# The late projections' rests on GpSimd, an earlier load of the third unit, and table loads ahead of their use

## The chip, the cores and the metric

The kernel runs on one core of a Trainium2 chip. The metric is the device time of one execution in microseconds (us). The kernel before was timed at 279.75 us, the median of three executions (279.37 to 280.05).

TensorE (PE, with its weight loads as PEld), VectorE (DVE), ScalarE (ACT), GpSimd (POOL) and SyncE (SP, here the issuer of all DMAs) each run their own list of instructions in order and wait for each other by semaphores.

## The reference

One sequence of 1024 tokens of 256 values goes through two blocks, each with a residual. The first is attention in a Fourier basis per head of 16 values; the second, which the change touches, is causal softmax attention with 16 heads whose output modulates the gate of an MLP of 1024 hidden values:

```python
x = x + attn_ref(layernorm(x), W_q, W_kv, W_o)      # normalised FFTs, cumulative sum, product
h0 = layernorm(x)
xr = rmsnorm(h0, ln1_w)
q, k, v = xr @ Wq.T, xr @ Wk.T, xr @ Wv.T           # 16 heads of 16
s = where(causal, q @ k.T / 4, lowest)
attn = (softmax(s) @ v) @ Wo.T
mod = 0.1 * tanh(attn @ A)
h = rmsnorm(h0, ln2_w)
gate = silu(h @ W_in.T + (mod * (h @ A)) @ B)
x = x + h0 + (gate * (h @ W_up.T)) @ W_down.T
```

Scores are wanted to nearly float32 exactness. So q and k are each split in three bf16 parts, and the score matmuls contract over stacked products of parts.

## The kernel before, in words

**Three stages.** Up to about 58 us the first block runs token tile by token tile (8 tiles of 128). Then comes the softmax attention, to about 200 us, and after it the MLP, to the end.

**Projections.** q and k of the second block come from eight projections (`PROJECTIONS`, numbered n = 0 to 7; half of the heads, half of the tokens, q or k). Projections 0 to 3 cover the first 512 tokens and are worked in beside the first block; 4 to 7, for the last 512 tokens, are *late*. Each is two f32 matmuls of 512 columns (L706, two halves) into a PSUM bank. The product is then split: ACT casts it to bf16 (`first_part`, L995), DVE subtracts that from the bank (`rest_of`, L1268, into one of two places of the tile `rest`), ACT casts the rest (`second_part`, L990), and POOL subtracts again for the third part (L1165). Each part is stored by SP into a DRAM tensor `spread` in as many copies as the stacks need (`store_part`), and `load_stacks(unit)` loads q and k stacks of one unit back once all six stores of its projections have landed.

**Units.** The attention goes through eight units (`UNITS`): a group of four heads by half of the queries. Units 0 and 1 have the first half of the queries, unit 2 is group 0 with the second half, and needs projections 4 and 5.

**Maxima.** For each unit PE makes score chunks into a ring of three PSUM banks (`use_ring`, L752, 16 or 32 chunks per unit), and DVE reduces each to row maxima with the mask (`maxima`, L1278). After the last chunk DVE splits the maxima in parts (L1312 to L1316), PE turns them (L744), ACT copies them (`read_rows`, L1082), and SP writes them as extra rows of the q stack (`store_rows`).

**Pairs and weighing.** With those rows in place PE makes transposed scores minus maximum, two heads at a time (`score_pair`, L767, with a mask matmul L773 on the diagonal), ACT takes the exponential (L1074), and PE weighs the values with it (`weigh`, L793).

**Values.** The values of the 8 token tiles (L724) are made by PE and copied by ACT (L999, L1001); tiles 3 to 7 are worked in among the late projections and maxima. No pair may start before all are there.

**The order.** `attention_order()` is a planner that runs when the program is built. With assumed durations it chooses what PE does next (a ring use, a pair, a weighing, half a late projection, half a tile of values, or a filler matmul `warm`, L783), and PE, ACT and DVE follow that one list, each with its own part. It does not model when the stacks of units 1 to 7 have landed: the wait for `stacked[u]` stands in PE's list before the unit's first chunk.

**Tables.** ACT holds one table of functions at a time. Before the first exponential and before the first silu a table load stands in its list.

Of the kernel before, what the change touches and what calls it, by code (L numbers as in the profile page):

```python
# [6 lines left out]
P = 128  # L7
# [6 lines left out]
NT = S // P  # L14
NI = D // P
# [121 lines left out]
WARM_NS, REST_NS, ROWS_NS, FIRST_ROWS_NS, LOOK_AHEAD = 230, 620, 3100, 4000, 400  # L137
# [3 lines left out]
EARLY_USES, EARLY_TILES = RING, 3  # L141


def attention_order():
# [13 lines left out]
    half, cast_at, rests_done = {PROJECT: 0, VALUES: 0}, None, 0.0  # L158
    never = float("inf")
    while step < NSTEP:  # L160
# [19 lines left out]
        if cast_at is not None and (kind == VALUES or kind == PROJECT and half[PROJECT]):  # L180
            dve = rests_done = max(dve, cast_at) + REST_NS
            cast_at = None
# [6 lines left out]
        if kind == RING_USE:  # L189
            order.append((kind, use))  # L190
            if USES[use][1] is None:
                pe = start + 220
                act = max(act, pe + handoff) + 580
                landed[USES[use][0]] = act + (ROWS_NS if USES[use][0] else FIRST_ROWS_NS)
            else:
                u, n = USES[use]
                keys = CHUNKS[UNITS[u][1]][n][3]
                pe = start + 30 + keys * 0.42
                dve = max(dve, pe + visible) + 85 + keys * 1.04
                if cast_at is not None:  # L200
                    dve = rests_done = max(dve, cast_at) + REST_NS
                    cast_at = None
# [79 lines left out]
def seq_preln_kernel(nc, x, xt, wq, wkv, wo_t, ln, fwq_t, fwk_t, fwv, fwo, a, b, win_t, wup_t,  # L282
                     wdown_t, consts, out):
    with ExitStack() as ctx:
# [79 lines left out]
        kv_sum = region_b.take(NT, D)  # L364
        prod = region_d.take(2, D)
# [6 lines left out]
        eps = sb("eps", [P, 2])  # L372
# [90 lines left out]
        part1, rest1, part2, part3 = (sem(n) for n in ("part1", "rest1", "part2", "part3"))  # L463
        vals_ready = sem("vals_ready")
# [18 lines left out]
        PSUM_QK, PSUM_C, PSUM_PT, PSUM_Y, PSUM_UT = (b8[0], b8[1], b8[2]), b8[3], b8[4], b8[5], b8[6]  # L483

# [4 lines left out]
        def _(sp):  # L489
# [97 lines left out]
        def _(pe):  # L587
# [123 lines left out]
            def values(t, i):  # L711
                if i == 0:
# [7 lines left out]
                    if t == EARLY_TILES:  # L720
                        pe.wait_ge(rest1, 2 * NI * NC)
# [54 lines left out]

            def warm(m):

                if m >= 2:
                    pe.wait_ge(exp_ready, m - 1)  # L780
                else:
                    pe.wait_ge(vals_ready, 2 * NT)
                nc.tensor.matmul(pair[m % 2][:, 0, :], q_stack[0:KROWS, 0, 0, 0, 0:P], k_stack[0:KROWS, 0, 0, 0, :],  # L783
                                 start=True, stop=True)
# [71 lines left out]
            for kind, n in ORDER:  # L856
                if kind == RING_USE:
                    use_ring(n)
                elif kind == PAIR:
                    if n == 0:  # L860
                        pe.wait_ge(pool_set, 2)
                        pe.wait_ge(vals_ready, 2 * NT)
# [77 lines left out]
        def read_pv(act, k):  # L940

            g, c = UNITS[k]
            act.wait_ge(pe_pv, UNIT_STEPS[k])
            nc.scalar.copy(o_t[:, g, c * BANK:(c + 1) * BANK], pv[:, :]).then_inc(ot_ready, 1)

        @block.scalar
        def _(act):
# [39 lines left out]
            def second_part(n):  # L987
                hf, c, w = PROJECTIONS[n]
                act.wait_ge(rest1, n + 1)
                nc.scalar.copy(part[w][hf][:, 1, c * BANK:(c + 1) * BANK], rest[:, n % 2, :]).then_inc(part2, 1)  # L990
# [54 lines left out]
            nc.scalar.activation(std1[:, :], mv2[:, :, 1], ACT.Sqrt, bias=eps[:, 0:1]).then_inc(std1_ready, 1)  # L1045

# [44 lines left out]
            for at, (kind, n) in enumerate(ORDER):  # L1091
# [35 lines left out]
        def _(pool):  # L1127
# [32 lines left out]
            for n in range(2 * NI * NC):  # L1160
                hf, c, w = PROJECTIONS[n]
                cols = slice(c * BANK, (c + 1) * BANK)
                pool.wait_ge(rest1, n + 1)
                pool.wait_ge(part2, n + 1)
                nc.gpsimd.tensor_tensor(part[w][hf][:, 2, cols], rest[:, n % 2, :], part[w][hf][:, 1, cols],  # L1165
                                        ALU.subtract).then_inc(part3, 1)

# [9 lines left out]
        def _(dve):  # L1177
# [152 lines left out]
            late_rest = None  # L1330
            for kind, number in ORDER:
                if late_rest is not None and kind in (PROJECT, FIRST_HALF[VALUES]):
                    rest_of(late_rest)
                    late_rest = None
                if kind == PROJECT:
                    late_rest = number
# [3 lines left out]
                if n is not None:  # L1340
                    maxima(number)
                    if late_rest is not None:
                        rest_of(late_rest)
                        late_rest = None
# [106 lines left out]
```

## Time and profile before

| | us |
|---|---|
| median of three executions | 279.75 |
| the profiled execution | 279.43 |
| its span, first to last instruction | 277.5 |
| PE busy | 260.7 |
| DVE busy | 189.0 |
| ACT busy | 148.2 |
| POOL busy | 32.6 |

The profile is one execution. Its span is 1.93 us shorter than its time. Busy time of PE holds the drain of each matmul, so that a PE shown as busy can still have room; how closely its starts follow each other tells more. A wait in brackets at the end of a row is the engine's idle time just before it, with what ended it. Matmuls in f32 appear as more than one instruction under one line, so "x2" of L706 is one half of a projection and "x4" of L724 one tile of values.

### The profile page before, as it was taken

What the parts mean: (1) busy time and instruction counts of PE and PEld (TensorE: products, weight loads), DVE (VectorE), ACT (ScalarE), POOL (GpSimd) and SP (SyncE); (2) the same over time, 40 slices, a digit from 0 to 9 for tenths busy, and PEclk for the clock granted to TensorE, in tenths of its full rate; (3) what the DMA queues carried; (4) which work ended last, traced back from release to release, by engine and by line L of the source; (5) the groups of instructions that cost most, each with busy time, mean ns of one, the idle gap of its engine ahead of it and who ended that gap; (6) DMA issues with size and microseconds to landing.
All of it is one profiled execution on the core that took longest, in us unless ns stands there. A gap on an engine that the chain in (4) does not pass through costs nothing.

```text
span 277.5 us, 4742 instructions
## 1 busy us (share of the span) xinstructions
PE 260.7 (94%) x1615; PEld 152.6 (55%) x1615; DVE 189.0 (68%) x639; ACT 148.2 (53%) x257; POOL 32.6 (12%) x30
## 2 busy tenths in 40 slices
PE   3999979979879999999999999999999999999996
PEld 3666746634444443344424533323586777778995
DVE  3078998759959999897869999963564663445111
ACT  2234565544455638648795689997616644434000
POOL 0932421412403600000000000000000000000000
PEclk9999999999999999999999999999999999999999
DMA  6950003597969417800000000000000000000111
GB/s 162 354 186 2 1 0 113 185 328 242 296 205 255 136 28 243 266 2 12 22 3 0 2 3 2 0 4 0 1 2 0 1 0 2 0 0 14 45 41 56
DMA packets 15824, 22.32 MB, mean 80 GB/s; under 512 B 1640, under 2 KB 12872, under 8 KB 15800
## 3 DMA queue, kind: packets, MB, share of 16 engines
q1 hardware_dynamic: 15800, 22.01, 25.5%
q8 instruction: 13, 0.21, 0.3%
q14 instruction: 11, 0.09, 0.1%
HBM read 14.37 MB, written 7.34 MB: 78 GB/s over the span
## 4 chain that ended last, share of the span: by engine, by line
PE 72%; DVE 9%; ACT 7%; DMA 5%; issue 4%; SPq 1%; POOL 1%; ACTq 0%; DVEq 0%; POOLq 0%
PE pair L883 12%; PE pv L793 12%; PE bank L752 11%; PE pair L767 10%; PE bank L929 8%; DMA k_stack<-spread 3%; PE pair L644 3%; ACT region_a L1074 3%; PE pair L773 2%; PE pv L883 2%; PE pair L706 2%; PE bank L599 1%; PE pv L706 1%; PE pair L893 1%; DMA region_a<-in_wq 1%
## 5 line engine op out<-in xcount | busy, mean ns | idle before, releaser
L1278 DVE CUSTOM_DVE_ANT_0 junk<-bank,cst 128x512 bf16<-128x512 f32 (+1 forms) x192 | 95.6, 554 | 14.8 <-PE bank L752 14.1
L1074 ACT ACTIVATE region_a<-pair 128x1024 f32<-128x1024 f32 (+3 forms) x96 | 73.1, 808 | 30.4 <-PE pair L773 23.5
L752 PE MATMUL bank<-k_stack,q_stack 96*128 96x512 bf16 (+1 forms) x192 | 50.2, 330 | 3.1 <-DMA k_stack<-spread 2.8
L767 PE MATMUL pair<-q_stack,k_stack 99*128 99x512 bf16 (+3 forms) x192 | 48.5, 327 | 1.8 <-ACT region_a L1074 1.1
L793 PE MATMUL pv<-region_a,vals 128*32 128x512 f32 (+3 forms) x384 | 41.0, 498 | 0.1
L752 PEld LDWEIGHTS bank<-k_stack,q_stack 96*128 96x128 bf16 x192 | 16.4, 96 | 42.2 <-DVE mpart L1278 30.2
L767 PEld LDWEIGHTS pair<-q_stack,k_stack 99*128 99x128 bf16 x192 | 17.5, 98 | 19.5 <-ACT region_a L1074 11.0
L773 PE MATMUL pair<-later_b,ident_b 128*128 128x128 bf16 x128 | 24.9, 219 | 0.0
L929 PE MATMUL bank<-w_down_hi,hidden 128*128 128x256 f32 x128 | 22.9, 281 | 0.0
L1117 ACT ACTIVATE vals<-pair 128x512 f32<-128x512 f32 x16 | 9.5, 597 | 21.6 <-PE pair L893 21.6
L929 PEld LDWEIGHTS bank<-w_down_hi,hidden 128*128 128x128 f32 x128 | 19.6, 188 | 0.0
L929 PE MATMUL bank<-w_down_lo,hidden 128*128 128x256 f32 x64 | 17.9, 279 | 0.0
L1403 DVE TENSOR_TENSOR vals<-vals,pair 128x512 f32<-128x512 f32 x11 | 7.6, 688 | 13.0 <-ACT vals L1117 13.0
L1278 DVE DVE_READ_ACCUMULATOR2_ANT mpart<- 128x1 f32 x192 | 16.0, 83 | 0.0
L644 PE MATMUL pair<-region_a,x_t 128*128 128x512 f32 x32 | 15.0, 596 | 0.7 <-ACT region_a L951 0.7
L1412 DVE TENSOR_TENSOR region_b<-bank,base 128x256 f32<-128x256 f32 x8 | 3.4, 425 | 17.0 <-PE bank L929 17.0
L793 PEld LDWEIGHTS pv<-region_a,vals 128*32 128x32 f32 x384 | 7.7, 108 | 12.1 <-issue 8.6
L773 PEld LDWEIGHTS pair<-later_b,ident_b 128*128 128x128 bf16 x128 | 12.6, 98 | 2.6
L883 PE MATMUL pair<-u_hi,w_in_hi 128*128 128x512 f32 x32 | 12.9, 404 | 0.0
L883 PE MATMUL pair<-u_hi,w_in_lo 128*128 128x512 f32 x32 | 12.7, 397 | 0.0
L883 PE MATMUL pair<-u_lo,w_in_hi 128*128 128x512 f32 x32 | 12.5, 390 | 0.0
L929 PEld LDWEIGHTS bank<-w_down_lo,hidden 128*128 128x128 f32 x64 | 12.0, 188 | 0.0
(150 smaller groups left out, 399.3 us busy)
## 6 DMA issues: line engine op xcount, KB each, us to landing
spread<-region_c SPq DMA_DIRECT2D x8, 384.0 KB, 2.7
q_stack<-spread SPq DMA_DIRECT2D x8, 384.0 KB, 4.2
k_stack<-spread SPq DMA_DIRECT2D x8, 384.0 KB, 4.9
spread<-region_c SPq DMA_DIRECT2D x8, 256.0 KB, 2.9
x_t<-in_xt SPq DMA_DIRECT2D x2, 512.0 KB, 7.7
region_b<-in_x SPq DMA_DIRECT2D x2, 512.0 KB, 9.0
spread<-region_c SPq DMA_DIRECT2D x8, 128.0 KB, 2.5
region_c<-in_wdown_t SPq DMA_DIRECT2D x2, 512.0 KB, 8.7
```

The lines of the kernel that those rows point to most:

```text
L644: last = nc.tensor.matmul(PSUM_QK[t % 3], x_t[:, i, t * P:(t + 1) * P], spec_w[:, i, :], start=(i == 0), stop=(i == NI - 1))
L706: product = nc.tensor.matmul(PART_BANKS[n % 4], weights[:, i, hf * P:(hf + 1) * P], u_t[:, i, c * BANK:(c + 1) * BANK], start=(i == 0), st ...
L752: nc.tensor.matmul(bank[use % RING][:, 0:keys], q_stack[0:KROWS, c, g, j, i % QT * P:(i % QT + 1) * P], k_stack[0:KROWS, g, k, j, 0:keys], ...
L767: last = nc.tensor.matmul(pair[m % 2][:, e, 0:BANK - q0], k_stack[0:KROWS + MROWS, g, b // QT, j, b % QT * P:(b % QT + 1) * P], q_stack[0: ...
L773: last = nc.tensor.matmul(pair[m % 2][:, e, 0:P], ident_b[:, :], later_b[:, :], start=False, stop=True)
L793: last = nc.tensor.matmul(pv[j * VW:(j + 1) * VW, q0:BANK], vals[:, b, g * G + j, :], probs[:, (m + j // 2) % PRING, j % 2, 0:BANK - q0], ...
L883: last = nc.tensor.matmul(out, w[:, i, cols], act[:, i, toks], start=(i == 0 and k == 0), stop=(stop and i == NI - 1 and k == len(passes) ...
L929: last = nc.tensor.matmul(b8[4 + t % 3][:, 0:D], hidden[f][:, part_h, toks], w[:, f, :], start=(f == 0 and k == 0), stop=(f == NF - 1 and ...
L1074: nc.scalar.activation(probs[:, m % PRING, :, 0:columns], pair[m % 2][:, :, 0:columns], ACT.Exp, scale=HD ** -0.5).then_inc(exp_ready, 1)
L1117: nc.scalar.activation(gate[:, n % 4, :], b8[n % 2], ACT.Silu).then_inc(silu_ready, 1)
L1278: nc.vector.tensor_tensor_reduce(junk[:, use % RING, 0:keys], bank[use % RING][:, 0:keys], cst[:, mask:mask + keys], 1.0, LOWEST, ALU.add, ...
L1403: nc.vector.tensor_tensor(gate[:, n % 4, :], gate[:, n % 4, :], UP_BANKS[n % 3], ALU.mult).then_inc(gated, 1)
```

## The change

The rests of projections 4 to 7 move from DVE to POOL. POOL cannot take them from PSUM, so ACT makes a whole f32 copy of each product after `first_part` (`copy_whole`), POOL subtracts the first part from that copy in place (a new `rest_of`), ACT casts it as before and POOL makes the third part. The copies of 4 and 5 lie in an unused half of `region_b`, those of 6 and 7 in `rest`. In SP's list the load of unit 2 now stands directly behind the stores of projections 4 and 5 and ahead of the first `store_rows`; the stores of 6 and 7 follow it. The planner no longer charges DVE for rests and charges ACT 1650 instead of 1100 per late projection. Two dummy activations make ACT load the table of the exponential just after the last square root, and that of silu just after the last exponential. The last group's `read_pv` waits for the third parts, since it writes over the copies.

```diff
-            at_values = 0 if tile > EARLY_TILES else rests_done if cast_at is None else dve + REST_NS
+            at_values = 0
...
-            act = max(act, pe + visible) + 550
-            cast_at = act + handoff
-            act += 550
+            act = max(act, pe + visible) + 1650
             project += 1
...
+        def rest_place(n):
+            return wholes[:, n % 2, :] if n in (LATE, LATE + 1) else rest[:, n % 2, :]
...
-            for n, k in ((4, 0), (5, 0), (4, 1), (4, 2), (6, 0), (5, 1), (5, 2), (7, 0), (6, 1)):
+            for n, k in ((4, 0), (5, 0), (4, 1), (4, 2), (5, 1), (5, 2)):
                 store_part(n, k)
+            load_stacks(2)
             store_rows(0)
-            load_stacks(2)
-            for n, k in ((7, 1), (6, 2), (7, 2)):
+            for n, k in ((6, 0), (7, 0)):
                 store_part(n, k)
             load_stacks(3)
+            for n, k in ((6, 1), (6, 2), (7, 1)):
+                store_part(n, k)
+            load_stacks(4)
             store_rows(1)
-            load_stacks(4)
+            store_part(7, 2)
...
-                    if t == EARLY_TILES:
-                        pe.wait_ge(rest1, 2 * NI * NC)
+                    if t in (4, 5):
+                        pe.wait_ge(whole, 2 * t - 7)
...
+            def copy_whole(n):
+                if n >= LATE + 2:
+                    act.wait_ge(part3, LATE)
+                nc.scalar.copy(rest_place(n), PART_BANKS[n % 4]).then_inc(whole, 1)
...
+            nc.scalar.activation(spare[:, 0:1], eps[:, 0:1], ACT.Exp)
...
                     first_part(n)
-                    if n > 2 * NI:
+                    if n >= LATE:
+                        copy_whole(n)
+                    if n > LATE:
                         second_part(n - 1)
                 elif kind == VALUES:
-                    if n == EARLY_TILES:
+                    read_values(n)
+                    if n == 4:
                         second_part(2 * NI * NC - 1)
-                    read_values(n)
...
+            nc.scalar.activation(spare[:, 1:2], eps[:, 0:1], ACT.Silu)
             read_modt(0)
             tanh(1)
...
+            def rest_of(n):
+                hf, c, w = PROJECTIONS[n]
+                pool.wait_ge(part1, n + 1)
+                pool.wait_ge(whole, n - LATE + 1)
+                nc.gpsimd.tensor_tensor(rest_place(n), rest_place(n), part[w][hf][:, 0, c * BANK:(c + 1) * BANK],
+                                        ALU.subtract).then_inc(late_rest, 1)
+
+            rest_of(LATE)
+            rest_of(LATE + 1)
+            for n in range(LATE + 2, 2 * NI * NC):
+                third_part(n - 2)
+                rest_of(n)
+            for n in range(2 * NI * NC - 2, 2 * NI * NC):
+                third_part(n)
```

PE's list around the first chunks of unit 2, before. L752 is a chunk, L724 values (x1 is half a tile), L744 the turn of a unit's maxima, L767 a pair:

```order
L724 MATMUL pv<-w_u,u_t 128x272
L752 MATMUL bank<-k_stack,q_stack 128x128
L724 MATMUL pair<-w_u,u_t 128x272
L752 MATMUL bank<-k_stack,q_stack 128x256
L752 MATMUL bank<-k_stack,q_stack 128x384
L724 MATMUL pair<-w_u,u_t 128x272
L752 MATMUL bank<-k_stack,q_stack 128x512 x2
L752 MATMUL bank<-k_stack,q_stack 128x128
L724 MATMUL pair<-w_u,u_t 128x272 x2
L724 MATMUL pv<-w_u,u_t 128x272 x2
L744 MATMUL bank<-ident_b,mparts 12x128 x4
L767 MATMUL pair<-q_stack,k_stack 128x512
```

The second of the two 512 chunks in one row is unit 2's first; values 3 to 5 stand ahead of it, 6 and 7 just behind, then the turn and the first pair.

The same place in the changed kernel (L753 a chunk, L725 values, L745 the turn):

```order
L753 MATMUL bank<-k_stack,q_stack 128x512
L725 MATMUL pair<-w_u,u_t 128x272
L753 MATMUL bank<-k_stack,q_stack 128x512
L753 MATMUL bank<-k_stack,q_stack 128x128
L725 MATMUL pair<-w_u,u_t 128x272
L725 MATMUL pv<-w_u,u_t 128x272 x2
L745 MATMUL bank<-ident_b,mparts 12x128 x4
L753 MATMUL bank<-k_stack,q_stack 128x512
L753 MATMUL bank<-k_stack,q_stack 128x256
L725 MATMUL pair<-w_u,u_t 128x272
```

The second 512 chunk is unit 2's first. Only half of values 3 stands ahead of it; the rest of 3, and 4 to 7, stand behind, mixed with unit 2's chunks, and the first pair comes only after eleven more of those than before.

POOL's list from the last sums of the first block on, before (L1165 is the third part, L1170 work on the matrix B):

```order
L1142 TENSOR_TENSOR region_b<-region_b,region_a 128x256
L1145 TENSOR_SCALAR region_e<-region_e,lnw 128x256
L1142 TENSOR_TENSOR region_b<-region_b,region_a 128x256
L1165 TENSOR_TENSOR region_c<-rest,region_c 128x512 x8
L1170 CAST region_d<-region_d 16x1024
```

And in the changed kernel (L1182 a third part, L1192 a rest):

```order
L1182 TENSOR_TENSOR region_c<-rest,region_c 128x512 x4
L1192 TENSOR_TENSOR region_b<-region_b,region_c 128x512 x2
L1182 TENSOR_TENSOR region_c<-region_b,region_c 128x512
L1192 TENSOR_TENSOR rest<-rest,region_c 128x512
L1182 TENSOR_TENSOR region_c<-region_b,region_c 128x512
L1192 TENSOR_TENSOR rest<-rest,region_c 128x512
L1182 TENSOR_TENSOR region_c<-rest,region_c 128x512 x2
```

The late part has eight operations where it had four. The third part of projection 5 (the second L1182 row of one from `region_b`) stands behind the rest of projection 6.

## Rows read from the trace of the kernel before

**Rows 1.** Chain of waits, 82 to 200 us: share of each line.
```profile
by line: PE pv L793 27.1%; PE bank L752 22.9%; PE pair L767 22.6%; ACT region_a L1074 6.0%; issue 5.8%; PE pair L773 5.5%; PE bank L808 2.0%; PE bank L744 1.4%; ACT region_b L944 1.1%; ACT L1074 1.1%; DVE junk L1278 1.1%; ACT w_up_hi L1089 
```
**Rows 2.** Stretch 108 to 176: length, busy PE, PEld, DVE, ACT, POOL, clock, DMA.
```profile
108.00:176.00 68.00, 67.08 (x510) 27.08 (x508) 59.62 (x237) 50.52 (x68) 0.00 (x0) 1.00 0.12 39
```
**Rows 3.** Chain in order of time, 67 to 80: start, length, what.
```profile
67.48 0.59 ACT region_c L995
68.07 0.53 ACT region_c L990
...
68.72 1.17 POOL region_c L1165
...
72.31 0.60 SPq L517
...
72.95 4.68 DMA k_stack<-spread
...
78.20 0.97 PE pair L724 x4
```
**Rows 4.** Timeline of PE, 61 to 81: start, length, line, idle time before.
```profile
61.83 1.08 PE L706 MATMUL pv<-u_t,region_e 128*128 128x512 f32 x2
...
77.76 0.43 PE L752 MATMUL bank<-k_stack,q_stack 96*128 96x512 bf16 x2 [1.32 <-DMA k_stack<-spread]
...
80.67 0.38 PE L767 MATMUL pair<-q_stack,k_stack 99*128 99x512 bf16 x1 [0.26 <-issue]
```
**Rows 5.** Timeline of DVE, 63 to 82.
```profile
63.06 0.42 DVE L1278 CUSTOM_DVE_ANT_0 junk<-bank,cst 128x256 bf16<-128x256 f32 x1
...
65.89 0.69 DVE L1268 TENSOR_TENSOR rest<-pair,region_c 128x512 f32<-128x512 f32 x1
...
72.00 0.29 DVE L1278 CUSTOM_DVE_ANT_0 junk<-bank,cst 128x128 bf16<-128x128 f32 x1 [0.27 <-PE bank L752]
...
73.65 0.29 DVE L1278 CUSTOM_DVE_ANT_0 junk<-bank,cst 128x128 bf16<-128x128 f32 x1
...
77.22 0.17 DVE L1313 CAST mparts<-mpart 128x16 bf16<-128x16 f32 x1
...
81.63 0.69 DVE L1278 CUSTOM_DVE_ANT_0 junk<-bank,cst 128x512 bf16<-128x512 f32 x1 [2.55 <-PE bank L752]
```
**Rows 6.** Timeline of ACT, 62 to 95.
```profile
62.95 0.59 ACT L995 CAST region_c<-pv 128x512 bf16<-128x512 f32 x1 [2.67 <-PE pv L706]
...
81.04 1.28 ACT L1074 ACT_TABLE_LOAD   x1
...
94.31 0.60 ACT L944 COPY region_b<-pv 128x512 f32<-128x512 f32 x1
```
**Rows 7.** Timeline of POOL at 48.
```profile
48.31 2.27 POOL L1165 TENSOR_TENSOR region_c<-rest,region_c 128x512 bf16<-128x512 f32 x2 [6.23 <-ACT region_c L990]
```
**Rows 8.** Chain in order of time, from a third part to unit 0's first chunk.
```profile
49.42 1.17 POOL region_c L1165
...
57.69 0.49 PE bank L752 x3
```
**Rows 9.** Chain in order of time, fillers at 101.
```profile
101.43 0.43 PE pair L783 x2
```
**Rows 10.** Timelines at the start of the MLP: ACT, DVE, PE.
```profile
208.28 1.28 ACT L1117 ACT_TABLE_LOAD   x1
209.57 0.60 ACT L1117 ACTIVATE vals<-pair 128x512 f32<-128x512 f32 x1
...
209.37 0.23 DVE L1380 TENSOR_TENSOR region_e<-onorm,region_e 128x64 bf16<-128x64 f32 x1
...
210.95 0.50 PE L883 MATMUL pair<-u_hi,w_up_hi 128*128 128x512 f32 x1 [0.68 <-DVE vals L1403]
```
**Rows 11.** Start of the program: PE's timeline, and the stretch 4 to 6.
```profile
4.27 3.75 PE L599 MATMUL bank<-cst,region_a 128*128 128x128 f32 x16 [4.27 <-DMA region_a<-in_wq]
...
4.00:6.00 2.00, 1.73 (x8) 1.76 (x9) 1.69 (x7) 0.00 (x0) 0.00 (x0) 1.00 0.97 222
```

More of the change, by code:

```diff
@@ L136 @@
 HALF_NS = {PROJECT: 880, VALUES: 465}
-WARM_NS, REST_NS, ROWS_NS, FIRST_ROWS_NS, LOOK_AHEAD = 230, 620, 3100, 4000, 400
+WARM_NS, ROWS_NS, FIRST_ROWS_NS, LOOK_AHEAD = 230, 3100, 4000, 400
 EARLY_USES, EARLY_TILES = RING, 3
+LATE = 2 * NI
 def attention_order():
@@ L157, in attention_order @@
     use, m, step, tile, project = EARLY_USES, 0, 0, EARLY_TILES, 2 * NI
-    half, cast_at, rests_done = {PROJECT: 0, VALUES: 0}, None, 0.0
+    half = {PROJECT: 0, VALUES: 0}
     never = float("inf")
@@ L179, in attention_order @@
             order += [(WARM, m)] * int((start - pe) // WARM_NS)
-        if cast_at is not None and (kind == VALUES or kind == PROJECT and half[PROJECT]):
-            dve = rests_done = max(dve, cast_at) + REST_NS
-            cast_at = None
         if kind in HALF_NS:
@@ L364, in seq_preln_kernel @@
         kv_sum = region_b.take(NT, D)
+        wholes = kv_sum[:, NT // 2:, :].rearrange("p t d -> p (t d)").rearrange("p (n m) -> p n m", m=BANK)
         prod = region_d.take(2, D)
@@ L371, in seq_preln_kernel @@
         scales = sb("scales", [P, NT])
-        eps = sb("eps", [P, 2])
+        eps, spare = sb("eps", [P, 2]), sb("spare", [P, 2])
         std1, scale1, bias1 = sb("std1", [P, NT]), sb("scale1", [P, NT]), sb("bias1", [P, NT])
@@ L463, in seq_preln_kernel @@
         part1, rest1, part2, part3 = (sem(n) for n in ("part1", "rest1", "part2", "part3"))
+        whole, late_rest = sem("whole"), sem("late_rest")
         vals_ready = sem("vals_ready")
@@ L775, in score_pair, with pairs_free @@
                 last.then_inc(pe_pair, 1)
+            def pairs_free():
+                pe.wait_ge(vals_ready, 2 * NT)
+                pe.wait_ge(rest1, LATE)
+                pe.wait_ge(whole, 2 * NI)
             def warm(m):
@@ L781, in warm @@
                 else:
-                    pe.wait_ge(vals_ready, 2 * NT)
+                    pairs_free()
                 nc.tensor.matmul(pair[m % 2][:, 0, :], q_stack[0:KROWS, 0, 0, 0, 0:P], k_stack[0:KROWS, 0, 0, 0, :],
@@ L861, in _ @@
                         pe.wait_ge(pool_set, 2)
-                        pe.wait_ge(vals_ready, 2 * NT)
+                        pairs_free()
                     score_pair(n)
@@ L943, in read_pv @@
             act.wait_ge(pe_pv, UNIT_STEPS[k])
+            if g == NG - 1:
+                act.wait_ge(part3, 2 * NI * NC)
             nc.scalar.copy(o_t[:, g, c * BANK:(c + 1) * BANK], pv[:, :]).then_inc(ot_ready, 1)
@@ L988, in second_part @@
                 hf, c, w = PROJECTIONS[n]
-                act.wait_ge(rest1, n + 1)
-                nc.scalar.copy(part[w][hf][:, 1, c * BANK:(c + 1) * BANK], rest[:, n % 2, :]).then_inc(part2, 1)
+                act.wait_ge(*((rest1, n + 1) if n < LATE else (late_rest, n - LATE + 1)))
+                nc.scalar.copy(part[w][hf][:, 1, c * BANK:(c + 1) * BANK], rest_place(n)).then_inc(part2, 1)
+            def copy_whole(n):
+                if n >= LATE + 2:
+                    act.wait_ge(part3, LATE)
+                nc.scalar.copy(rest_place(n), PART_BANKS[n % 4]).then_inc(whole, 1)
             def first_part(n):
@@ L1159, in _, with third_part @@
             add_to_sum(6)
-            for n in range(2 * NI * NC):
+            def third_part(n):
                 hf, c, w = PROJECTIONS[n]
                 cols = slice(c * BANK, (c + 1) * BANK)
-                pool.wait_ge(rest1, n + 1)
+                pool.wait_ge(*((rest1, n + 1) if n < LATE else (late_rest, n - LATE + 1)))
                 pool.wait_ge(part2, n + 1)
-                nc.gpsimd.tensor_tensor(part[w][hf][:, 2, cols], rest[:, n % 2, :], part[w][hf][:, 1, cols],
+                nc.gpsimd.tensor_tensor(part[w][hf][:, 2, cols], rest_place(n), part[w][hf][:, 1, cols],
                                         ALU.subtract).then_inc(part3, 1)
+            for n in range(LATE):
+                third_part(n)
[11 more added lines that the diff above has]
+            for n in range(2 * NI * NC - 2, 2 * NI * NC):
+                third_part(n)
             steps = Counted(pool_steps)
@@ L1328, in low_half @@
                         .then_inc(wsplit_ready, 1)
-            late_rest = None
             for kind, number in ORDER:
[L1332 to L1336, printed above, removed]
                 if kind != RING_USE:
```

6 lines of the change are left out of this document (removed).

## The prediction

> **What bounds the kernel now.** I read the chain of waits first, cut to the attention (82 to 200 us), and look at whose work it runs through. PE's lines hold over four fifths of it: weighing, chunks, pairs and their masks [rows 1]. The table by stretches says the same: from 108 to 176 PE is busy 67.1 of 68.0 us, DVE 59.6, ACT 50.5 [rows 2]. So from 82 on the attention is paced by PE, and what PE has not done when unit 2 begins is done later, at the price of its full duration. Busy time holds drains, so a little room is left; it is weighed below.
>
> Then the chain in order of time around the late projections. It runs from ACT's casts (67.48, 68.07) through POOL's third part of projection 5 (68.72 for 1.17, to 69.89), through SP's list of stores and the first row of maxima, to the load of unit 2 (72.31) and its landing (72.95 + 4.68 = 77.63) [rows 3]. PE begins unit 2 at 77.76 after a wait of 1.32, and the first pair at 80.67 [rows 4]. DVE has finished unit 1 at 77.2, and after two chunks waits 2.55, until 81.63 [rows 5]. In this stretch, then, the end is set by when unit 2's stack lands. Last I read the start of the MLP, where PE waits 0.68 at 210.95 behind a table load [rows 10].
>
> **What goes from DVE.** Four rests of 0.69 each, about 0.60 apart from the next instruction as the maxima overlap their ends: 2.4 us [rows 5]. Unit 1's maxima, done at 77.2, would be done at about 74.8. That is worth something only if unit 2's stack is there; DVE already waited for it before.
>
> **When unit 2's stack lands.** I walk the new lists with durations of the rows.
> - The second half of projection 4 is unchanged: starts 61.83 on PE, and ACT takes the bank at 62.95, 1.12 later [rows 4, 6].
> - Projection 5's halves now stand behind more chunks: three, first half, four, second half. A chunk may be issued when the maximum three uses before it is done. DVE takes up the first of these seven at 63.06, and four of them take 1.65 (72.00 to 73.65) [rows 5]; the fourth is done at about 64.9, the seventh chunk goes out behind it, and the second half starts at 65.3.
> - ACT: first part of 5 at 65.3 + 1.12 = 66.4. ACT's operations of this size take 0.59 and start 0.5 apart (a cast by the casts of rows 3, a f32 copy from PSUM by the 0.60 of L944) [rows 3, 6]. Copy of 5 done 67.4, second part of 4 done 68.0.
> - POOL: an operation of this size takes 1.13 to 1.17 [rows 3, 7]; a rest writes f32 instead of bf16, for which I take the same. Rest of 4 is long done; rest of 5 67.5 to 68.7, third part of 4 to 69.8.
> - Next in POOL's list is the rest of projection 6, ahead of the third part of 5. Projection 6 must therefore be made first. Its halves stand around the turn of unit 0, which waits for the split of unit 0's maxima (its last three maxima end about 66.7, and four small steps of 0.17 each with what lies between make 0.8, so 67.5), and behind the next two chunks, which wait for maxima done at 67.8 and 68.2. Second half at 68.5, ACT at 69.6, its copy done 70.6, rest of 6 to 71.8, third part of 5 to 73.0.
> - Then store, landing, load, landing. For unit 0 the same steps took from 49.42 + 1.17 = 50.59 to the first chunk at 57.69: 7.1 us [rows 8]. Unit 2 starts at 80.1.
>
> Before, the third part of 5 was done at 69.89, but SP came to the load only at 72.31, as other stores and the row of maxima stood ahead [rows 3]. The move in SP's list wins those 2.4 us back; the longer way through ACT and POOL costs 3.1, and contention is bounded by 7.1 against 7.9 (69.89 to 77.76). Unit 2's first chunk comes 2.3 us later than before, up to 3.1.
>
> **What waits behind it.** PE waits for the stack in its list. It has done unit 1's chunks by about 73.8 and half of values 3 by 74.2, and then stands for 6.0 us. Behind the wait are two and a half tiles of values more than before; a tile takes 0.97 [rows 3], so 2.4 us. Against this, the five fillers of the old order at 101 to 103 are gone: 0.43 for two, 1.1 in all [rows 9]; and the 0.26 before the first pair [rows 4]. PE's account at equal work: +2.3 + 2.4 − 1.1 − 0.3 = +3.3 us. DVE's own account is milder: its third chunk of unit 2 comes behind chunk, half tile, tile and turn on PE, at 80.1 + 2.5 = 82.6 instead of 81.63, +1.0.
>
> The first pair moves from 80.67 to about 87, eleven chunks later in the order. The exponential's load (1.28 [rows 6]) then lies in ACT's pause before 62.95 (2.67 long [rows 6]): nothing on the path, and the gain is hidden, as the first exponential is late anyway.
>
> How much of the 3.3 arrives at 200 us? At most all; at least nothing, if PE catches up in the hidden room. Visible room from 108 to 176 is 68.0 − 67.1 = 0.9 [rows 2], and there is about as much again before and after. I take 1.3 back: +2.0.
>
> **The silu table.** Before: load at 208.28 for 1.28, silu to 210.17, product by DVE, PE at 210.95 after 0.68 idle [rows 10]. The load now goes into ACT's pause before. Silu could then start at 208.28, but DVE is held until 209.37 + 0.23 = 209.6 by the parts of the modulation, so PE starts at about 210.35: −0.6 us. Bounds 0 (another wait there) and −0.68 (all of PE's wait).
>
> What ScalarE: Activation LUTs in the Trainium skill (What ACT_TABLE_LOAD costs) says is that a drain of about 1.38 us comes with each load of 1.28. The rows show the load alone, with silu 0.01 behind it. By the page each moved load would be worth 2.66 instead of 1.28 as an estimate; PE's wait caps the gain either way.
>
> **Sum.** 279.43 (profiled execution) + 2.0 − 0.6 = 280.8. That execution lies 0.32 below the median of the runs, 279.75; set against the median I forecast 281.1 us. Ends of the unknowns, on the same footing: all of 3.3 and 0.8 more for the landing, no gain at silu: 283.9; nothing arriving: 279.1.
>
> **Rivals.**
> 1. *The backlog is worked off* (chance 0.20). PE has hidden room, DVE paces, and DVE's +1.0 goes in its 8.4 us of idle time between 108 and 176 [rows 2]. Only silu's 0.6 is left: 279.1. For it: in the new order as many pairs as in the old stand ahead of unit 3's turn. It decides if that room is 3.3 us or more. Against: PE's share in rows 1.
> 2. *The stack lands in time* (0.14). If POOL or ACT is quicker than walked, or the landing shorter, and unit 2 starts at 75.7, when DVE is ready after unit 1's split: 75.7 − 77.8 = −2.1, values +2.4, fillers and wait −1.4, silu −0.6: −1.7, 278.1. Against: it needs 4.4 us out of a chain of which each piece has a row.
> 3. *The clock falls* (0.12). PE stands 6.0 us before unit 2; in the trace it stands longest at the start, 4.27, and works at full granted clock (1.00, the 2.4 GHz level) right after [rows 11], so nothing here speaks for it. What the clock would cost: if the 4.4 us of values behind the wait ran at the 1.2 GHz level, twice as long, +4.4 at most; half of that is 283.3. TensorE: Matmul & The Clock Gate in the Trainium skill (Part 1) has it that idleness halves the clock until activity releases it; by that rule this rival is what happens, and the 4.27 at the start speaks against, though what PE did before the program is in no row.
>
> **Chances.** What a measurement of this kernel can tell from no change is about 0.2%, 0.56 us: 279.2 to 280.3. Forecast 0.54 (0.46 of it above 280.3, 0.08 within); rival 1: half within, half below; rival 2 below; rival 3 above. Slower 0.58, within 0.18, faster 0.24. The forecast's own range is 279.8 to 282.8; with the rivals 278.6 to 283.4, which leaves out the faster part of rival 2 and the dearer half of rival 3.
>
> **What would show it.** In the changed profile: POOL's third part of 5 ending near 73 and PE's first unit 2 chunk near 80 behind a wait of about 6 for `k_stack`; DVE idle some 4.5 us there; first pair near 87; no fillers at 101; no table load between tanh and silu, and PE's wait there nearly gone. The prediction is wrong if unit 2 starts before 77.8, or if it starts at 80 and the MLP still begins at about the old time; the second would say that PE was not the pace after 82.

## The result, and the profile after

| | before | after |
|---|---|---|
| median of the executions, us | 279.60 (4) | 283.71 (4) |
| their range, us | 279.37 to 280.05 | 282.67 to 284.55 |
| ratio, with its 95% interval | | 1.0154 (1.0132 to 1.0175) |
| profiled execution, us | 279.43 | 282.67 |
| its span, us | 277.5 | 280.7 |

The changed kernel is slower by 4.1 us. The forecast was 281.1, which is 1.35 more than the 279.75 it started from, with a range to 283.4: the sign was right and the size was a third of what came.

First the stretch around unit 2 in the chain of waits of the changed kernel (start, length, what), which answers to [rows 3].
```profile
70.27 1.17 POOL region_c L1182
71.46 1.70 DMA spread<-region_c
73.17 0.56 SPq L515
73.77 4.46 DMA k_stack<-spread
78.37 0.69 PE bank L753 x2
```
The load now follows the third part's own store with nothing else of SP between, as the diff promises, but that third part ends at 71.44 instead of 69.89. PE's timeline (start, length, line, in brackets the idle time before and what ended it) answers to [rows 4]:
```profile
56.45 0.49 PE L753 MATMUL bank<-k_stack,q_stack 96*128 96x128 bf16 x3 [1.35 <-DMA k_stack<-spread]
...
72.06 0.62 PE L725 MATMUL pair<-w_u,u_t 128*128 128x272 f32 x2
...
78.37 0.69 PE L753 MATMUL bank<-k_stack,q_stack 96*128 96x512 bf16 x2 [5.69 <-DMA k_stack<-spread]
78.85 1.22 PE L725 MATMUL pair<-w_u,u_t 128*128 128x272 f32 x2
...
87.82 0.38 PE L768 MATMUL pair<-q_stack,k_stack 99*128 99x512 bf16 x1 [0.26 <-ACT ha L1014]
```
PE stands for 5.69 us. Behind the stand the same half tile of values (L725, x2) takes 1.22 where it took 0.62 before it. Two stretches of 2 us give the reason (start and end, length, then busy time of PE, PEld, DVE, ACT, POOL, the granted clock, DMA share, GB/s); the last line is the long stretch of [rows 2]:
```profile
74.00:76.00 2.00, 0.00 (x0) 0.00 (x0) 1.14 (x3) 0.00 (x0) 0.76 (x1) 0.84 0.72 211
76.00:78.00 2.00, 0.00 (x0) 0.00 (x0) 0.00 (x0) 0.00 (x0) 0.00 (x0) 0.50 1.03 290
78.00:80.00 2.00, 1.63 (x5) 1.16 (x6) 0.91 (x4) 0.00 (x0) 0.00 (x0) 0.50 1.09 396
80.00:82.00 2.00, 2.00 (x8) 1.06 (x7) 0.00 (x0) 0.53 (x3) 0.00 (x0) 0.50 1.01 272
82.00:84.00 2.00, 1.86 (x11) 1.03 (x10) 1.22 (x5) 1.34 (x4) 0.97 (x1) 0.95 0.79 246
...
108.00:176.00 68.00, 66.95 (x510) 26.40 (x510) 57.13 (x229) 51.26 (x70) 0.00 (x0) 1.00 0.14 46
```
The clock falls to 0.50, the 1.2 GHz level, while PE stands, and is still there until 82, with PE at work again. From 108 to 176 PE is idle 1.05 of 68.0 us, against 0.92 before: the room that was to give time back was not used. DVE is busy 2.5 less there and has only more idle time.

Last, the end of the attention and the start of the MLP (ACT, then PE), which answers to [rows 10]:
```profile
204.41 0.59 ACT L952 COPY region_b<-pv 128x512 f32<-128x512 f32 x1 [0.54 <-PE pv L799]
205.01 1.28 ACT L1127 ACT_TABLE_LOAD   x1
...
211.77 0.26 ACT L1064 ACTIVATE tanh_a<-attn_a 128x64 f32<-128x64 f32 x1 [4.79 <-DVE attn_a L1388]
211.93 0.58 ACT L1134 ACTIVATE vals<-pair 128x512 f32<-128x512 f32 x1
...
214.01 0.50 PE L889 MATMUL pair<-u_hi,w_up_hi 128*128 128x512 f32 x1
```
No table load stands between tanh and silu, and PE's first product of the MLP no longer waits.

**How the runs are set against each other.** A program's start shifts from one execution to the next (unit 0's first chunk at 56.45 here, at 57.69 in [rows 8]). I therefore measure from the start of that chunk, U0, to the start of the last copy of weighed values by ACT (here the row at 204.41). Before, that copy is this row of ACT's timeline:
```profile
200.66 0.59 ACT L944 COPY region_b<-pv 128x512 f32<-128x512 f32 x1 [0.55 <-PE pv L793]
```
| kernel | U0 | last copy | between | against before | unit 2's first chunk, from U0 |
|---|---|---|---|---|---|
| before | 57.69 | 200.66 | 142.97 | 0 | 20.07 |
| after | 56.45 | 204.41 | 147.96 | +4.99 | 21.92 |
| e1, after with PE kept busy | 57.37 | 203.77 | 146.40 | +3.43 | 22.03 |
| e2, after, order by the late stack | 56.50 | 201.90 | 145.40 | +2.43 | 24.46 |
| e3, after, third part sooner | 57.01 | 204.06 | 147.05 | +4.08 | 20.43 |
| e12, e3 with PE kept busy | 58.21 | 202.72 | 144.51 | +1.54 | 20.14 |
| e9, third part sooner and order | 56.97 | 199.09 | 142.12 | −0.85 | 21.49 |
| e10, after with the old order | 57.34 | 201.58 | 144.24 | +1.27 | about 21.9 |
| e8, before with load and tables | 57.03 | 198.71 | 141.68 | −1.29 | 19.35 |
| e4, before with silu's table | 57.38 | 200.41 | 143.03 | +0.06 | 20.14 |
| e5, before with the load | 57.43 | 199.68 | 142.25 | −0.72 | 19.35 |
| e6, before with the exponential's table | 57.95 | 200.34 | 142.39 | −0.58 | 20.05 |
| e13, e8 with the rests of 6 and 7 on GpSimd | 57.26 | 199.72 | 142.46 | −0.51 | not needed |

Each row is one execution. Two profiles with the same work in this stretch lie 0.06 apart (before and e4) and 0.28 apart (e9 and its second set, 141.84), so differences of that size are not read. The medians further down hold the varying start as well. Beside the sets of runs the kernel before had 279.60, 278.66, 279.28 or 279.10, so between experiments only the ratios to it compare, not the medians.

What lies behind the last copy, up to the end of the span, is 280.7 − 204.41 = 76.29 after and 277.5 − 200.66 = 76.84 before: the silu table gave 0.55. So 4.99 − 0.55 = +4.44 is to be explained, beside 4.1 between the medians; the profiled execution of after is 1.04 under its median, and its unit 0 starts 1.24 sooner than that of before.

### The profile page after: what moved, and what is told of

The parts are those of the page before. It is cut to its first block, busy times and chain, and to the rows that moved or that the text cites. A ratio compares the mean times of both kernels' runs of the same rounds, so it can differ in the third digit from the quotient of the medians.

```text
span 280.7 us, 4742 instructions
## 1 busy us (share of the span) xinstructions
PE 260.0 (93%) x1610; PEld 152.1 (54%) x1610; DVE 187.6 (67%) x635; ACT 150.5 (54%) x263; POOL 37.1 (13%) x34
## 4 chain that ended last, share of the span: by engine, by line
PE 74%; DVE 8%; DMA 5%; ACT 5%; issue 4%; POOL 1%; SPq 1%; ACTq 0%; DVEq 0%; POOLq 0%
PE pair L889 14%; PE pv L799 11%; PE bank L753 11%; PE pair L768 10%; PE bank L935 8%; DMA k_stack<-spread 3%; PE pair L645 3%; ACT region_a L1088 2%; PE pv L889 2%; PE pair L774 2%; PE bank L814 1%; PE pv L707 1%; PE pair L899 1%; PE bank L600 1%; DMA spread<-region_c 1%
## 5 line engine op out<-in xcount | busy, mean ns | idle before, releaser
L1088 ACT ACTIVATE region_a<-pair 128x1024 f32<-128x1024 f32 (+3 forms) x96 | 74.0, 809 | 29.3 <-PE pair L774 21.2
L753 PE MATMUL bank<-k_stack,q_stack 96*128 96x512 bf16 (+1 forms) x192 | 50.0, 331 | 7.7 <-DMA k_stack<-spread 7.0
L753 PEld LDWEIGHTS bank<-k_stack,q_stack 96*128 96x128 bf16 x192 | 16.1, 97 | 47.3 <-DVE mpart L1313 26.5
```

Source lines behind the costliest of these rows:

```text
L753: nc.tensor.matmul(bank[use % RING][:, 0:keys], q_stack[0:KROWS, c, g, j, i % QT * P:(i % QT + 1) * P], k_stack[0:KROWS, g, k, j, 0:keys], ...
L1088: nc.scalar.activation(probs[:, m % PRING, :, 0:columns], pair[m % 2][:, :, 0:columns], ACT.Exp, scale=HD ** -0.5).then_inc(exp_ready, 1)
```

## The experiments

My theory after the result: the late stack and the values queued behind it cost what I had worked out, all of it arrives, and the fallen clock comes on top. Rivals: the fall costs nothing because PE waits anyway, and the cause is elsewhere (DVE, GpSimd); or the order alone is to blame, wherever the stack lands.

**e1: PE kept busy in the wait.** 24 small products ahead of unit 2's first chunk, into a PSUM tile that is not yet in use; nothing else changed.
```diff
 if kind == RING_USE:
+    if USES[n] == (2, 0):
+        pe.wait_ge(whole, 2)
+        for _ in range(FILLERS):
+            nc.tensor.matmul(pair[1][:, 0, :], q_stack[0:KROWS, 0, 0, 0, 0:P],
+                             k_stack[0:KROWS, 0, 0, 0, :], start=True, stop=True)
     use_ring(n)
```


> The changed kernel with 24 filler matmuls on TensorE (0.22 us each, 5.2 us in all) in the stand of 5.7 us ahead of unit 2's first chunk; nothing else moves. Theory A (the time is lost by the late stack, by the values behind it, and by a clock at half for some 4 us after the stand): granted clock 1.00 throughout, the values behind the stand back to 0.93 us a tile from 1.83, about 1.8 us faster than the changed kernel, some 281.9 us. Theory B (TensorE does not set the pace after 82 us, so the slow clock costs nothing; all the loss is VectorE's stream): clock 1.00 as well, but the time stays within 0.6 of 283.7.

Measured: 281.94 us, ratio 1.0110 (1.0082 to 1.0138). PE's first chunk of unit 2, and a stretch that had 0.50 in the changed kernel:
```profile
79.40 0.43 PE L754 MATMUL bank<-k_stack,q_stack 96*128 96x512 bf16 x2 [0.59 <-DMA k_stack<-spread]
...
78.00:80.00 2.00, 1.41 (x8) 0.67 (x7) 0.19 (x1) 0.00 (x0) 0.00 (x0) 1.00 1.04 341
```
The stack lands at the same distance from U0 (22.03 against 21.92), the clock stays at 1.00, and 4.99 becomes 3.43. The fall costs 1.56 us in the profiled executions, by the only thing that differs; the ratios give 1.2, with about 1 either way. The other 3.43 is there with the clock up.

**e2: the order told when the stack comes.** The planner holds unit 2's first chunk until 20.4 us, so that the values are issued ahead of it.
```diff
+STACK_NS = 20400
...
+            if (u, n) == (2, 0):
+                at_use = max(at_use, STACK_NS)
```


> The changed kernel with one rule more in the planner: unit 2's first chunk is not planned before 20.4 us of its own time, when the stack landed in the changed kernel's trace. Values 3 to 7 and three pairs then stand ahead of the wait. Theory A: the 4.2 us of values fill the stand, the clock stays up: -1.8 for the clock, -2.4 for the values that no longer queue behind, 279.5 us or a little less. Theory B: the stack still lands at the same time and VectorE's maxima of unit 2 begin as late, so no more than 1 us comes back, 282.7 or more.

Measured: 283.49 us, the median of four; ratio 1.0129 (1.0063 to 1.0195) without the longest. Its executions differ in the granted clock: the profiled one kept 1.00 and took 280.14, the three others had a mean of 0.988 and took 283.47 to 284.36. The first pair in the profiled one:
```profile
78.67 0.38 PE L771 MATMUL pair<-q_stack,k_stack 99*128 99x512 bf16 x1 [1.81 <-DMA q_stack<-mrows]
```
With the values moved, PE waits 1.81 for the row of maxima instead, which SP now sends behind unit 2's load. In the table e2 is 2.43 over before, at full clock, and 1.00 under e1. Unit 2 itself is put later here (24.46), behind that wait; how much of the 2.43 is due to which was not tested apart. Filling the stand by another order is no cure while the stack is late, which speaks against the second rival; e12 below tests it with the order unchanged. Where the clock fell in the three others is in no profile.

**e3: the third part of 5 made sooner.** On ACT the second part of 5 goes ahead of the first part of 6, and on GpSimd the third part ahead of the rests of 6 and 7.
```diff
                 if kind == PROJECT:
+                    if n == LATE + 2:
+                        second_part(n - 1)
                     first_part(n)
...
-                    if n > LATE:
+                    if n > LATE and n != LATE + 2:
                         second_part(n - 1)
...
                 third_part(n - 2)
+            for n in range(LATE + 2, 2 * NI * NC):
                 rest_of(n)
```


> The changed kernel with the third part of projection 5 ahead of the rest of 6 in GpSimd's list, and ScalarE's second part of 5 ahead of its work on 6. Theory A (unit 2's stack is late because that third part stands behind projection 6): third part of 5 ends near 69.5 instead of 71.4, unit 2 starts 1.9 us earlier, stand 3.8 instead of 5.7; at least 1.9 us faster, 281.8, and 280 if the clock then stays up. Theory C (the landing is set by the DMA queue or SP's list, not by GpSimd): unit 2 starts at most 0.5 earlier, 283.2 or more.

Measured: 282.35 us, ratio 1.0122 (1.0096 to 1.0148).
```profile
77.44 0.69 PE L753 MATMUL bank<-k_stack,q_stack 96*128 96x512 bf16 x2 [4.18 <-DMA k_stack<-spread]
...
78.00:80.00 2.00, 2.00 (x7) 1.53 (x6) 0.91 (x4) 0.45 (x2) 0.00 (x0) 0.50 1.07 352
...
82.00:84.00 2.00, 2.00 (x9) 1.31 (x8) 1.56 (x5) 0.47 (x2) 1.15 (x1) 0.70 0.76 219
```
Unit 2 starts 1.5 sooner after U0, but PE still stands 4.18, the clock still falls, and only 0.91 of the 1.5 comes back.

**e12: e3 and e1 together** (17 of the small products).


> The changed kernel with the third part of 5 sooner (as in the run of that edit alone) and 17 filler matmuls, 3.7 us, in the stand that is left. Theory A (late stack, clock and values behind are three separate prices): the clock stays at 1.00, unit 2 starts 1.5 us sooner than in the changed kernel; 1.5 us over the kernel before remain, from the values that still queue behind. Rival: the fillers alone left 3.1 over, and if the sooner stack adds nothing with the clock up, 3 remain.

Measured: 280.90 us, ratio 1.0062 (1.0038 to 1.0086).
```profile
78.35 0.43 PE L754 MATMUL bank<-k_stack,q_stack 96*128 96x512 bf16 x2 [0.22 <-DMA k_stack<-spread]
```
With the clock up in both, the sooner third part takes 3.43 (e1) to 1.54: 1.89 us is the price of the late stack, with the order unchanged, so the order alone is not to blame. Unit 2 starts as long after U0 as before (20.14 against 20.07), and the kernel is still 1.54 slower there: what is left is the order. By the median e12 is 1.7 over before, where its profile with silu's 0.55 taken off gives 1.0, so the split of 3.43 into stack and order is good to some 0.7 us.

Between e3 and e12 the clock is worth 147.05 − 144.51 = 2.54 (1.7 by the ratios, with about 1 either way), beside 1.56 above. The order behind the wait is the same in both. What differs is how long PE then works at 0.50: from 78.37 to about 82.2 in the changed kernel, where 82 to 84 has a mean of 0.95, and from 77.44 to about 83.2 in e3, where it has 0.70. Half of 3.8 and of 5.8 is 1.9 and 2.9, an estimate from these windows that is somewhat above the 1.56 and 2.54.

**e9: e3's third part and e2's rule** (with 18.5 us), and no small products.


> Both edits of the two kernels before (planner rule at 18.5 us, third part of 5 sooner). Theory A: the stand is filled and the stack 1.9 us sooner; -1.8 clock, -2.4 values, -1.9 stack: 277.6 us, faster than the kernel before by some 2 us, since VectorE is 2.4 us ahead and the silu table costs 0.6 less. Theory B: the gains don't add, as TensorE's other work sets the end: 279.5 as with the planner rule alone.

Measured: 277.32 us, ratio 0.9943 (0.9917 to 0.9970), clock 1.00.
```profile
72.58 1.08 PE L728 MATMUL pair<-w_u,u_t 128*128 128x272 f32 x4
73.50 1.08 PE L728 MATMUL pv<-w_u,u_t 128*128 128x272 f32 x4
74.42 2.00 PE L728 MATMUL pair<-w_u,u_t 128*128 128x272 f32 x8
...
77.91 0.38 PE L771 MATMUL pair<-q_stack,k_stack 99*128 99x512 bf16 x1 [0.58 <-ACT ha L1017]
```
The values run where the changed kernel stands. Against e12, at the same clock, this order is worth 144.51 − 142.12 = 2.39 us (3.2 by the ratios, with about 1 either way). That is not the price of the values alone: e9's list also puts the first pair ahead of unit 2, whose first chunk starts 1.35 later after U0, and has six fillers near 100 again (L792; five before, none in e12). A second set of executions of the same kernel:


> The changed kernel with the planner rule and the third part of 5 sooner, once more with more rounds and on the same chip as the mix. As measured: 1.4 to 1.6 us faster than the kernel before. Theory A: VectorE's relief is worth little beyond what the early load and the tables bring, so it is within 0.6 us of the mix. Rival: the relief of 2.4 us comes through and it is 1 us or more faster than the mix.

Measured: 277.84 us, ratio 0.9951 (0.9933 to 0.9970); from U0 to the last copy 141.84. It beats both kernels.

**e10: the changed kernel with the old order** (the planner of before, which counts rests on DVE, put back whole; all else as changed).
```diff
+WARM_NS, REST_NS, ROWS_NS, FIRST_ROWS_NS, LOOK_AHEAD = 230, 620, 3100, 4000, 400
...
+        if cast_at is not None and (kind == VALUES or kind == PROJECT and half[PROJECT]):
+            dve = rests_done = max(dve, cast_at) + REST_NS
```


> The changed kernel, with its rests on GpSimd, its list of SP and its early tables, but with the planner's code of before, so that TensorE's list is the old one: projections 5 to 7 early, values 3 to 5 ahead of unit 2. Theory A (the new order with its stand costs the time; the work moved to ScalarE and GpSimd does not): projection 6 is made earlier, the third part of 5 ends near 71 on the clock of before, unit 2 starts within 0.5 us of 77.8, no long stand, clock 1.00; 0.3 to 0.9 faster than the kernel before. Theory D (the longer way over ScalarE and GpSimd alone makes it late): unit 2 starts 2 us late here too and the time is 1.5 us or more above the kernel before.

Measured: 280.63 us, ratio 1.0032 (1.0008 to 1.0055). The old order takes 3.72 of the 4.99 away (projection 6 comes earlier in it, so that the third part of 5 ends 13.28 after U0 instead of 14.99). But with DVE relieved and the load first this should have been faster than before. Neither forecast is met: unit 2 starts 1.8 late as in theory D, but PE does not wait for the stack, and the time is not 1.5 above before. DVE's timeline in it:
```profile
66.53 0.69 DVE L1321 CUSTOM_DVE_ANT_0 junk<-bank,cst 128x512 bf16<-128x512 f32 x1
67.26 1.16 DVE L1356 CAST mparts<-mpart 128x16 bf16<-128x16 f32 x1
68.46 1.08 DVE L1357 TENSOR_TENSOR mrest<-mpart,mparts 128x16 f32<-128x16 f32 x1
69.57 1.08 DVE L1358 CAST mparts<-mrest 128x16 bf16<-128x16 f32 x1
70.69 1.08 DVE L1359 TENSOR_TENSOR mparts<-mrest,mparts 128x16 bf16<-128x16 f32 x1
```
and GpSimd's, then the turn of unit 0 on PE, then the clock:
```profile
66.13 1.16 POOL L1200 TENSOR_TENSOR region_b<-region_b,region_c 128x512 f32<-128x512 f32 x1 [1.16 <-ACT region_b L1011]
67.24 1.16 POOL L1190 TENSOR_TENSOR region_c<-region_b,region_c 128x512 bf16<-128x512 f32 x1
68.35 1.16 POOL L1200 TENSOR_TENSOR rest<-rest,region_c 128x512 f32<-128x512 f32 x1
69.46 1.16 POOL L1190 TENSOR_TENSOR region_c<-region_b,region_c 128x512 bf16<-128x512 f32 x1
70.58 1.16 POOL L1200 TENSOR_TENSOR rest<-rest,region_c 128x512 f32<-128x512 f32 x1
...
71.91 0.38 PE L753 MATMUL bank<-ident_b,mparts 128*12 128x128 bf16 x4 [2.94 <-DVE mparts L1359]
...
74.00:76.00 2.00, 2.00 (x6) 1.31 (x6) 1.19 (x5) 0.45 (x2) 0.00 (x0) 0.50 0.95 303
```
The four small steps that take 0.17 in [rows 5] take 1.08 to 1.16 here, and each ends within 0.03 of the end of an operation of GpSimd. PE stands 2.94 for them, and its clock is 0.50 from 74 to 76, after the stand. The maximum at 66.53, which reads PSUM, keeps its 0.69 beside GpSimd.

**e4, e5, e6: one part alone, on the kernel before.** e4 loads silu's table ahead of the modulation, e6 the exponential's behind the first square root, e5 issues unit 2's load ahead of the row of maxima and of the stores of 6 and 7.
```diff
+            nc.scalar.activation(spare[:, 1:2], eps[:, 0:1], ACT.Silu)
             read_modt(0)
```
```diff
             nc.scalar.activation(std1[:, :], mv2[:, :, 1], ACT.Sqrt, bias=eps[:, 0:1]).then_inc(std1_ready, 1)
+            nc.scalar.activation(spare[:, 0:1], eps[:, 0:1], ACT.Exp)
```
```diff
-            for n, k in ((4, 0), (5, 0), (4, 1), (4, 2), (6, 0), (5, 1), (5, 2), (7, 0), (6, 1)):
+            for n, k in ((4, 0), (5, 0), (4, 1), (4, 2), (5, 1), (5, 2)):
                 store_part(n, k)
-            store_rows(0)
             load_stacks(2)
-            for n, k in ((7, 1), (6, 2), (7, 2)):
+            store_rows(0)
+            for n, k in ((6, 0), (7, 0), (6, 1), (7, 1), (6, 2), (7, 2)):
```


> The kernel before with the load of silu's table moved ahead of the last tanh, nothing else. Theory A: 0.6 us faster (TensorE's wait of 0.68 at the start of the MLP nearly gone). Rival: the wait is taken over by VectorE's parts of the modulation or the hidden work behind, no change within 0.2.

> The kernel before with the load of the exponential's table moved to ScalarE's pause after the last square root, nothing else. Theory A (TensorE has chunks to do while the first exponential waits): at most 0.4 us faster. Rival: the 1.28 us of the load stand on the chain between the first pair and the third, and 1 us or more is won.

> The kernel before with SP's list of the change only: unit 2's load directly behind the stores of projections 4 and 5, ahead of the first row of maxima and of the stores of 6 and 7. The third part of 5 ends at 69.9 as before, so unit 2 lands 0.8 us earlier (7.1 instead of 7.9 behind it). Theory A (unit 2's start sets TensorE's account): 0.5 to 0.9 us faster. Rival: the first row of maxima, now behind the load, holds up the first pair, and nothing is gained or 0.5 lost.

Measured: e4 278.85 us, 0.9980 (0.9961 to 1.0000), with PE's 0.68 of wait gone; e6 278.81 us, 0.9976 (0.9956 to 0.9996); e5 278.22 us, 0.9954 (0.9937 to 0.9971). In e5 PE's first chunk of unit 2 comes 19.35 after its U0 (57.43), 0.72 sooner than before:
```profile
76.78 0.43 PE L752 MATMUL bank<-k_stack,q_stack 96*128 96x512 bf16 x2 [0.60 <-DMA k_stack<-spread]
```
In the table e5 is 0.72 under before: unit 2's 0.72 arrives in full. e6 is 0.58 under it, more than the 0.4 that was put as its most. e4 changes nothing up to the last copy, and what lies behind it is 76.29 instead of 76.84, the same 0.55 as in the changed kernel. By the ratios e5 is clear of noise; the intervals of e4 and e6 end at 1.0000 and 0.9996. None of the three needs the rests on GpSimd.

**e8: the three together on the kernel before**, the rests left on DVE.


> The kernel before with SP's list of the change and both early table loads, but with all rests on VectorE and the old planner. If the three gains add (1.1 for the load, 0.4 for each table, as measured one by one), 1.9 us faster than before. Theory A says that this holds, as they lie in three different places. Rival: the exponential's load and the earlier stack free the same wait, and only 1.5 come.

Measured: 277.61 us, ratio 0.9940 (0.9916 to 0.9963). In the table the gains add: −1.29, where e5 and e6 have −0.72 and −0.58. With silu's 0.55 that is 1.84 us, by the medians 1.5, so the runs do not decide between 1.9 and the rival's 1.5. It is as fast as e9, which has DVE relieved as well: moving the rests brings nothing over this that these runs can tell.

**e13: e8 with only the rests of 6 and 7 on GpSimd.**


> The mix on the kernel before (SP's list, both tables) with only the rests of projections 6 and 7 on GpSimd; those of 4 and 5, on which unit 2's load hangs, stay on VectorE. Theory A: unit 2 lands as early as in the mix, VectorE has 1.2 us less to do; between 0 and 1 us faster than the mix. Rival (VectorE's small steps that split a unit's maxima wait for GpSimd's operations, as the run with the old order showed): a split is held up and the gain is lost, equal to the mix or slower.

Measured: 278.35 us, ratio 0.9969 (0.9948 to 0.9989), 0.7 above e8. Unit 0's split is held up as in e10:
```profile
67.26 1.12 DVE L1352 CAST mparts<-mpart 128x16 bf16<-128x16 f32 x1
...
70.05 0.58 PE L756 MATMUL bank<-ident_b,mparts 128*12 128x128 bf16 x4 [2.02 <-DVE mparts L1355]
```
The clock is 1.00 from 68 to 70 and 0.51 from 70 to 72, and the mean of this execution is 0.994. The twelve executions differ in it: the four with a mean of 0.999 or 1.00 took 276.67 to 277.72, as e8 does (276.27 to 277.89), and the eight with 0.993 or 0.994 took 278.05 to 279.37. So the 0.7 goes with the fallen clock, and where the clock stays up the moved rests cost nothing that shows. Whether the split was held up in the four as well is in no profile.

## Why the prediction was right or wrong

Two steps of the prediction failed: the 1.3 us that it took back for hidden room, where nothing came back, and the clock, which it put at nothing and which cost 1.56. Set side by side, from e1 and e12:

| step | forecast | measured |
|---|---|---|
| unit 2 later, in PE's account | +2.3 | +1.89 (e1 to e12) |
| the order: values behind the wait +2.4, fillers and first pair's wait −1.4 | +1.0 | +1.54 (e12 against before) |
| PE's account | +3.3 | +3.43 (e1) |
| taken back by hidden room | −1.3 | 0 |
| clock | 0 | +1.56 (after to e1) |
| silu table | −0.6 | −0.55 |

The measured terms add up to the 4.44 of the profiled executions by construction. That the account comes so near, 3.3 against 3.43, is in part luck: the stack is 0.4 under its forecast and the order 0.5 over.

- **Relief of DVE, right.** Unit 1's split of maxima begins 16.79 after U0 instead of 19.53: 2.7 sooner, 2.4 forecast. It was worth nothing there, since DVE then waits for the same stack. That the split itself is slowed by GpSimd (0.44 and 1.08 for its first two steps, instead of 0.17) was not foreseen.
- **Landing of unit 2's stack, right in its place, a little too late.** The longer way through ACT and POOL costs 2.8 (third part's end 14.99 after U0, before 12.20), 3.1 forecast; unit 2 is 1.85 later, 2.3 forecast, and PE stands 5.69 where 6.0 was forecast. The first pair comes 31.37 after U0, where the forecast 87 would be 29.3; in e1, with the clock up, it comes at 29.82. One sentence of the walk does not fit its own sum: the earlier load is said to win 2.4 back, but the 2.3 rests on 7.9 − 7.1 = 0.8, and e5 measured 0.72.
- **The order, right in its kind, too cheap.** +1.0 was forecast, 1.54 measured. The fillers did go, but the first pair still has a wait of 0.26 (the row at 87.82). The 2.4 of the values was not measured by itself.
- **"I take 1.3 back", wrong.** I read 0.9 us of idle PE in 68.0 [rows 2] as room in which it could catch up. The changed kernel has 1.05 there and e1 has 1.06 (66.94 of 68.00 busy): that idle time did not shrink. The account of 3.3 arrived as 3.43 with the clock up. All of 3.3 should have gone into the sum, and rival 1 was given 0.20 too easily from the same reading.
- **The clock at nothing, wrong.** Rival 3 had the mechanism, and I gave it 0.12. Its 283.3 lies near the result by two errors that offset: 2.2 for the clock, which cost 1.56, and the 1.3 taken back, which did not come. The low chance was given because PE ran at 1.00 after standing 4.27 at the program's start [rows 11]. That row does not carry the inference: e3 stands 4.18 in the middle of the program and comes out at 0.50. In the changed kernel the clock is 0.50 from 76 to 82 and back at a mean of 0.95 from 82 to 84, with PE at work since 78.37. The rule of the Trainium skill (TensorE: Matmul & The Clock Gate, Part 1), idleness halves the clock until activity releases it, agrees with this trace.
- **Silu's table, right** (0.55 after, and PE's wait gone; e4 alone 0.20%). **The exponential's table**: it was put at nothing in the new order; in the old order, by e6, it is worth 0.58 us in the profiled execution and 0.24% by the ratio, with an interval that begins at 0.04%. In the new order it was not tested apart.
- **The range** ended at 283.4 because it counted the clock and the lost room as alternatives. They add up: 281.1 + 1.3 + 1.6 = 284.0, beside the median of 283.71.

## What to carry to other kernels

When one engine sets the pace, a wait in its list costs its full length where no ready work fills it: the 0.72 by which e5's stack is sooner arrived in full, and the changed kernel's account of 3.3 as 3.43. Idle time of 1 us in 68 is no reserve, unless a run shows that it shrinks. If a change makes TensorE stand in mid-program, price the clock with it, or put work that is ready ahead of the wait; e9 needed only another order of the same instructions and an earlier third part for 6 us. Before moving work off an engine, look whether that engine is waiting at the place: here the cheap parts of the edit (load first, tables early) gave all the gain that these runs found.

## What the runs showed of the hardware that I had not expected

Small steps of VectorE on SBUF wait for operations of GpSimd. In e10 four steps of 128x16 elements took 1.08 to 1.16 instead of 0.17, in step with GpSimd's operations of 1.16. In the changed kernel, in the split of unit 1, one step took 1.08 and the one before it, which began 0.41 before the end of an operation of GpSimd, took 0.44; the two after GpSimd's last operation took 0.17:
```profile
72.50 1.15 POOL L1192 TENSOR_TENSOR rest<-rest,region_c 128x512 f32<-128x512 f32 x1 [1.07 <-ACT rest L1003]
73.61 1.15 POOL L1182 TENSOR_TENSOR region_c<-rest,region_c 128x512 bf16<-128x512 f32 x1
...
73.24 0.44 DVE L1348 CAST mparts<-mpart 128x16 bf16<-128x16 f32 x1
73.72 1.08 DVE L1349 TENSOR_TENSOR mrest<-mpart,mparts 128x16 f32<-128x16 f32 x1
```
In the kernel before, unit 0's split happens to lie between two operations of GpSimd, and its steps took 0.17 each:
```profile
66.52 1.16 POOL L1165 TENSOR_TENSOR region_c<-rest,region_c 128x512 bf16<-128x512 f32 x1 [8.98 <-ACT region_c L990]
68.72 1.16 POOL L1165 TENSOR_TENSOR region_c<-rest,region_c 128x512 bf16<-128x512 f32 x1 [1.05 <-ACT region_c L990]
...
67.69 0.17 DVE L1313 CAST mparts<-mpart 128x16 bf16<-128x16 f32 x1
```
A maximum that reads PSUM was not stretched (0.69 in e10 beside GpSimd). The Trainium skill says in GPSIMD Engine Reference (Key points) that the engine shares its SBUF interfaces with VectorE, with contention where a VectorE instruction has two SBUF inputs or runs in a 2-port mode. The trace agrees for the subtraction (two SBUF inputs, 1.08); that the cast, with one input, took 1.16 is by that rule a 2-port mode, which no run here shows by itself. So GpSimd was no free place for the rests: run next to a chain of small VectorE steps, it made PE wait 2.94 in e10.
